# One branch instead of four on TensorE between two graph layers, and a last norm in which TensorE adds y and the shift row

**Trace summary.** How to read it: one execution, slowest core, us unless ns; L and a number is a source line. 1 busy time by engine, 2 the same in 40 slices (tenths; PEclk the granted TensorE clock), 3 DMA queues, 4 the chain that set the end, 5 groups by cost and what they waited for, 6 DMA issues and landing times.

```text
span 2856.3 us, 35302 instructions
## 1 busy us (share of the span) xinstructions
PE 2239.6 (78%) x13018; PEld 1444.1 (51%) x13018; DVE 1570.8 (55%) x2582; ACT 500.8 (18%) x805; POOL 1664.6 (58%) x1781
## 2 busy tenths in 40 slices
PE   3678676777777787767778777878787999999991
PEld 2455554555554555545555555555554444455551
DVE  3566666666666666666666666666637111212117
ACT  1011111111111111111112111111114111111113
POOL 7777777777777777777777777777722000012220
PEclk7565767656777777777787888778888999999995
DMA  6233343434444444454554555555589687786641
GB/s 220 76 99 105 100 114 99 124 105 129 114 129 114 135 121 136 129 139 132 146 145 134 152 145 158 158 156 171 148 178 294 250 299 274 257 289 249 249 175 45
DMA packets 453788, 456.48 MB, mean 160 GB/s; under 512 B 160549, under 2 KB 399626, under 8 KB 453354
## 3 DMA queue, kind: packets, MB, share of 16 engines
q1 hardware_dynamic: 233694, 281.21, 29.2%
q0 software_dynamic: 53584, 109.44, 14.4%
q10 hardware_dynamic: 166332, 63.48, 9.1%
HBM read 368.88 MB, written 85.11 MB: 159 GB/s over the span
## 4 chain that ended last, share of the span: by engine, by line
PE 50%; POOL 17%; DMA 15%; issue 9%; DVE 7%; DVEq 1%; ACT 0%; POOLq 0%; SPq 0%; ACTq 0%
POOL big L714 17%; PE pb L1390 14%; DMA big<-xw,big 13%; PE pb L1493 9%; PE pb L1494 9%; PE pb L1311 8%; DVE big L903 4%; PE pb L1363 3%; PE pb L1353 2%; PE pb L1422 2%; PE pb L1369 1%; DMA big<-at 1%; PE pb L1511 1%; DVEq L838 1%; DMA xw<-big 1%
## 5 line engine op out<-in xcount | busy, mean ns | idle before, releaser
L714 POOL DMA_INDIRECT big<-xw,big x1612 | 1525.0, 946 | 493.5 <-issue 451.8
L1311 PE MATMUL pb<-big 64*128 64x512 f32 x808 | 322.2, 885 | 475.0 <-DVE big L903 473.2
L1390 PEld LDWEIGHTS pb<-big 128*128 128x128 f32 x3232 | 554.8, 267 | 227.5 <-issue 179.2
L903 DVE TENSOR_TENSOR big<-pb,big 128x512 f32<-128x512 f32 x404 | 260.3, 686 | 704.6 <-DMA big<-xw,big 695.0
L1597 ACT CAST tmp<-pb 128x784 f16<-128x784 f32 x392 | 318.3, 812 | 1646.3 <-PE pb L1363 1594.6
L1390 PE MATMUL pb<-big 128*128 128x64 f32 x3232 | 588.2, 358 | 0.4 <-DVE big L903 0.4
L829 DVE TENSOR_TENSOR big<-pb,big 128x2048 f16<-128x2048 f32 x196 | 447.7, 2284 | 0.8
L831 DVE TENSOR_TENSOR big<-pb,big 128x1568 f16<-128x1568 f32 x196 | 349.0, 1781 | 0.0
L1311 PEld LDWEIGHTS pb<-big 64*128 64x128 f32 x808 | 80.6, 244 | 506.0 <-DVE big L903 500.0
L1363 PE MATMUL pb<-big 128*128 128x98 f16 x3136 | 257.7, 238 | 37.1 <-DVE big L831 35.6
L1363 PEld LDWEIGHTS pb<-big 128*128 128x128 f16 x3136 | 237.6, 122 | 79.9 <-DVE big L831 45.9
(11 more groups left out here) (225 smaller groups left out, 1645.5 us busy)
## 6 DMA issues: line engine op xcount, KB each, us to landing
at<-tmp SPq DMA_DIRECT2D x196, 392.0 KB
big<-at SPq DMA_DIRECT2D x24, 3200.0 KB, 11.3
big<-at SPq DMA_DIRECT2D x24, 3072.0 KB, 19.7
big<-at ACTq DMA_DIRECT2D x32, 896.0 KB
big<-xw,big POOLq DMA_INDIRECT x1612
big<-in_ea SPq DMA_DIRECT2D x202, 64.0 KB
big<-at SPq DMA_DIRECT2D x13, 896.0 KB
big<-at ACTq DMA_DIRECT2D x24, 336.0 KB
```

What stands on the lines that cost most here:

```text
L714: nc.gpsimd.indirect_dma_start(gath[:, T8 * (n % NG) + t % T8, :], None, xw_d, bass.IndirectOffsetOnAxis(ap=src_i[:, t:t + 1], axis=0)).th ...
L903: nc.vector.tensor_tensor(msg[:, T8 * (n % 2) + 4 * q:T8 * (n % 2) + 4 * q + 4, :], PB[:, q, :].rearrange("p (t f) -> p t f", f=D), gath[: ...
L1311: last = nc.tensor.matmul(PB[:, q, :], ea[4 * ED * q:4 * ED * q + 4 * ED, n % NG, :], edge_w[4 * ED * q:4 * ED * q + 4 * ED, 4 * q:4 * q + ...
L1390: last = nc.tensor.matmul(PB[:, 2 + n % 2, 0:WIN], msg[:, T8 * (n % 2) + t, :], hot_win[:, T8 * (n % 2) + t, :], start=(t == 0), stop=(t = ...
```

**Timings so far.**

| what | value |
|---|---|
| time, median of 3 runs | 2859.34 us (2858.33 to 2863.21) |
| the profiled execution, its time and its span | 2858.09 us, 2856.3 us |
| TensorE matmuls busy | 2239.6 us (78%) |
| GpSimd busy | 1664.6 us (58%) |
| VectorE busy | 1570.8 us (55%) |
| ScalarE busy | 500.8 us (18%) |
| 2215 to 2500 us: TensorE busy, granted clock | 281.00 us of 285, 0.99 |
| 2500 to 2795 us: TensorE busy, granted clock | 292.61 us of 295, 1.00 |
| 2795 to 2809 us: TensorE busy, VectorE busy, granted clock | 2.94 us, 10.18 us, 0.58 |
| 2809 to 2840 us: VectorE busy, granted clock | 30.93 us of 31, 0.50 |
| last norm: starts of L1270 in three groups in a row | 2827.15, 2832.11, 2837.06 us |
| fp16 chunk of 98 products of 512 columns, first of layer 2 | 2204.80 to about 2228.7 us |

**Reference program.**

```python
# layers 0, 1, 2: edge-weighted sum; mean aggregation with two weights; degree-normalised aggregation
x = layernorm(x + L0(x)); x = layernorm(x + L1(x)); x = layernorm(x + L2(x))
# layer 3
z = tanh(segment_sum((x @ gcn_w)[src] * norm, dst) + gcn_b)
g = sigmoid(z @ gate_w + gate_b)
xl = x @ lin_w + lin_b
out = relu((1 - g) * xl + g * z)
out = (out - out.mean(0)) * rsqrt(out.var(0) + 1e-5) * bn_gamma + bn_beta
x = layernorm(x + out)          # over the 128 features of each node
```

**Patch.** On TensorE the bodies for layers 0, 1 and 2 and the one between them stand in a single branch ahead of the first chunk; the wait for `s_y` moves into it, and the fast path waits for `s_acc` instead. In the last norm TensorE copies `y` into PSUM by a product with the identity, adds the shift row by a second one, and VectorE adds the sum in PSUM to `x*k_row` in two pieces of 4 and 3 blocks. ScalarE takes the root of a group ahead of the rows of the group before it, and VectorE computes the rows of the last group. ScalarE also starts the load of `x` only once all stores of `xw` have landed.

```diff
@@ -449,55 +451,54 @@
-        def general_pe(pe, k, g_off):
+        def general_pe(pe, k):
             g = s_g[k]
             before = max(k - 1, 0)
-            with pe.If(g_off > 0):
-                if k == 3:
+            if k == 3:
...
@@ -1263,17 +1264,15 @@
             def wide(row):
                 return row.unsqueeze(1).broadcast_to([P, BT, D])
 
-            scaled_at, sum_at = [], []
             for t in range(NT + 2):
                 at_t = slice((t - 2) * BT, (t - 1) * BT)
                 if t < NT:
-                    nc.vector.tensor_tensor(blocks(x, t), blocks(x, t), wide(k_row), ALU.mult)
-                    scaled_at.append(bn_at(nc.vector.tensor_tensor(blocks(y, t), blocks(y, t), wide(b_row), ALU.add)))
+                    scaled = bn_at(nc.vector.tensor_tensor(blocks(x, t), blocks(x, t), wide(k_row), ALU.mult))
                 if t >= 2:
                     v.wait_ge(s_bn_act, t)
                     recip_at = bn_at(nc.vector.reciprocal(rstd[:, at_t], rstd[:, at_t]))
                 if 1 <= t <= NT:
-                    v.wait_ge(s_bn, sum_at[t - 1])
+                    v.wait_ge(s_bn_sum, t)
                     for b in range(BT):
                         last = nc.vector.bn_stats(stats[:, t % 2, b, :], x[:, (t - 1) * BT + b, :])
                     stats_at = bn_at(last)
@@ -1281,13 +1280,22 @@
                     v.wait_ge(s_bn, recip_at)
                     shift_at.append(bn_at(nc.vector.scalar_tensor_tensor(out=shift[:, at_t], in0=mean_var[:, at_t, 0], scalar=-1.0, in1=rstd[:, at_t], op0=ALU.mult, op1=ALU.mult)))
                 if t < NT:
-                    v.wait_ge(s_bn, scaled_at[t])
-                    sum_at.append(bn_at(nc.vector.tensor_tensor(blocks(x, t), blocks(x, t), blocks(y, t), ALU.add)))
+                    v.wait_ge(s_bn, scaled)
+                    v.wait_ge(s_bn_y, t + 1)
+                    for q, (b0, b1) in enumerate(((0, 4), (4, BT))):
+                        here = x[:, t * BT + b0:t * BT + b1, :]
+                        last = nc.vector.tensor_tensor(here, here, PB[:, 2 + 2 * (t % 3) + q, 0:(b1 - b0) * D].rearrange("p (b f) -> p b f", f=D), ALU.add)
+                    last.then_inc(s_bn_sum, 1)
                 if 1 <= t <= NT:
                     v.wait_ge(s_bn, stats_at)
                     for b in range(BT):
                         last = nc.vector.bn_aggr(mean_var[:, (t - 1) * BT + b, :], stats[:, t % 2, b, :])
                     aggr_at.append(bn_at(last))
+            v.wait_ge(s_bn, shift_at[NT - 1])
+            v.wait_ge(s_walk[4]["st0"], 16 * (NT // 2))
+            for b in range(NB - BT, NB):
+                last = nc.vector.tensor_scalar(xn[0][:, b - (NB - BT), :], x[:, b, :], rstd[:, b:b + 1], shift[:, b:b + 1], ALU.mult, ALU.add)
+            last.then_inc(s_walk[4]["xn0"], 1)
 
         @block.tensor
         def _(pe):
@@ -1462,9 +1470,9 @@
                 q += 1
 
             g_off = off(pe)
-            general_pe(pe, 0, g_off)
-
             with pe.If(g_off > 0):
+                pe.wait_ge(s_y, NCH)
+                general_pe(pe, 0)
                 for t in range(NT):
                     pe.wait_ge(s_redo["act"], 2 + 2 * t)
                     for b in range(BT):
@@ -1475,8 +1483,9 @@
                         last = nc.tensor.matmul(PB[:, 4 + b // 4, b % 4 * P:b % 4 * P + P], xnT[:, b, :], wts[:, W_R1, :], start=True, stop=True)
                     last.then_inc(s_redo["pe"], 1)
                 pe.wait_ge(s_redo["dve"], REDO_ROWS + 5 * NT)
-            general_pe(pe, 1, g_off)
-            pe.wait_ge(s_y, NCH)
+                general_pe(pe, 1)
+                general_pe(pe, 2)
+            pe.wait_ge(s_acc, NCK)
 
             def main(j, between):
                 k, q, c, nb = 2 + j // NCH, j % NCH, j % 2, width(j)
...
                 main(j, behind(j - 1, LATE))
             main(NCH - 1, behind(NCH - 2, LATE_TAIL))
             lin(NCH - 1)
-            general_pe(pe, 3, g_off)
+            with pe.If(g_off > 0):
+                general_pe(pe, 3)
             for j in range(NCH, 2 * NCH - 1):
                 main(j, behind(j - 1, LATE))
             tail = 2 * NCH - 1
@@ -1565,12 +1574,33 @@
             turned_z(tail)
             gate_products(tail)
 
+            def y_rows(t):
+                for q, (b0, b1) in enumerate(((0, 4), (4, BT))):
+                    nc.tensor.matmul(PB[:, 2 + 2 * (t % 3) + q, 0:(b1 - b0) * D], ident[:, :], y[:, t * BT + b0:t * BT + b1, :], start=True, stop=False)
+
+            pe.wait_ge(s_gated["zts"], NCH)
+            pe.wait_ge(S["y"], 2 * NCH)
+            pe.wait_ge(s_gated["gb"], NCH)
+            for t in range(3):
+                y_rows(t)
             pe.wait_ge(s_bn, 6)
             nc.tensor.matmul(PB[:, 0, 0:D], ones[:, :], lane_rows[:, 0, :], start=True, stop=False)
             nc.tensor.matmul(PB[:, 0, 0:D], ones[:, :], lane_rows[:, 1, :], start=False, stop=True).then_inc(s_bn_pe, 1)
             pe.wait_ge(s_bn, 12)
             nc.tensor.matmul(PB[:, 1, 0:D], ones[:, :], twice_1[:, 0, :], start=True, stop=False)
             nc.tensor.matmul(PB[:, 1, 0:D], ones[:, :], twice_1[:, 1, :], start=False, stop=True).then_inc(s_bn_pe, 1)
+            def shift_row(t):
+                pe.wait_ge(s_bn, 16)
+                for q, (b0, b1) in enumerate(((0, 4), (4, BT))):
+                    last = nc.tensor.matmul(PB[:, 2 + 2 * (t % 3) + q, 0:(b1 - b0) * D], ident[:, :], bn_row[:, 1, :].unsqueeze(1).broadcast_to([P, b1 - b0, D]), start=False, stop=True)
+                last.then_inc(s_bn_y, 1)
+
+            for t in range(3):
+                shift_row(t)
+            for t in range(3, NT):
+                pe.wait_ge(s_bn_sum, t - 2)
+                y_rows(t)
+                shift_row(t)
 
         @block.scalar
         def _(act):
@@ -1583,6 +1613,8 @@
                         act.wait_ge(s_rowst[t % 2], 16 * (t // 2))
                     nc.scalar.copy(xwS[:, T8 * (t % 2) + 4 * q:T8 * (t % 2) + 4 * q + nb, :], PB[:, 2 * (t % 2) + q, 0:nb * P].rearrange("p (b n) -> p b n", n=P)).then_inc(s_rowev, 1)
 
+            for h in range(2):
+                act.wait_ge(s_rowst[h], 16 * TURNS[h])
             act.wait_ge(s_const, 2)
             act.dma_start(x[:, 0:NB - 1, :], x_d[0:(NB - 1) * P, :].rearrange("(b p) f -> p b f", p=P)).then_inc(s_in["x"], 16)
             act.dma_start(x[0:LAST, NB - 1, :], x_d[(NB - 1) * P:N, :]).then_inc(s_in["x"], 16)
@@ -1780,8 +1812,9 @@
                 at_t = slice(t * BT, t * BT + BT)
                 act.wait_ge(s_bn, aggr_at[t])
                 nc.scalar.activation(rstd[:, at_t], mean_var[:, at_t, 1], ACT.Sqrt, bias=eps_ln[:, 1:2]).then_inc(s_bn_act, 1)
-                act.wait_ge(s_bn, shift_at[t])
-                rows(4, t, t % 2, t // 2)
+                if t > 0:
+                    act.wait_ge(s_bn, shift_at[t - 1])
+                    rows(4, t - 1, (t - 1) % 2, (t - 1) // 2)
 
 
 def layout(a):
```

More of the change, by code:

```diff
@@ L329, in build @@
         s_bn_pool = sem("bn_pool")
+        s_bn_y = sem("bn_shifted_y")
+        s_bn_sum = sem("bn_summed")
         block = ctx.enter_context(nc.Block())
@@ L450, in loads @@
             return 48 if k == 0 else 32
-        def general_pe(pe, k, g_off):
+        def general_pe(pe, k):
             g = s_g[k]
             before = max(k - 1, 0)
-            with pe.If(g_off > 0):
-                if k == 3:
[L457 to L466, removed]
-                    if k == 0:
[L468 to L500, removed]
@@ new lines, in general_pe @@
+            if k == 3:
+                for q in range(NCH):
+                    pe.wait_ge(s_w3["lo"], q + 1)
+                    if q >= 2:
+                        pe.wait_ge(s_redo["dve"], REDO_WALK + 3 * NT + q - 1)
+                    for b in range(CB * q, min(CB * q + CB, NB)):
+                        for part_of in range(2):
+                            last = nc.tensor.matmul(PB[:, 2 + q % 2, (b - CB * q) * P:(b - CB * q + 1) * P], parts_of[3][part_of][:, b, :], ident16[:, :], start=(part_of == 0), stop=(part_of == 1))
+                    last.then_inc(s_redo["pe"], 1)
+                pe.wait_ge(s_redo["dve"], REDO_WALK + 3 * NT + NCH)
@@ new lines, in general_pe @@
+            with pe.Fori(0, NH) as n:
+                if k == 0:
+                    pe.wait_ge(g["in"], before * NH * loads(k) + n * loads(k) + loads(k))
+                    for q in range(2):
+                        last = nc.tensor.matmul(PB[:, q, :], ea[:, 0, :], edge_w[:, 4 * q:4 * q + 4, :], start=True, stop=True)
+                    last.then_inc(g["ew"], 1)
+                    pe.wait_ge(g["msg"], 2 * n + 2)
+                else:
+                    pe.wait_ge(g[f"gathered{k}"], n * (16 * T8) + 16 * T8)
+                pe.sem_inc(s_seen, 1)
+                with pe.Fori(0, NB) as b:
+                    pe.wait_ge(g["hot"], before * NH * NB + n * NB + b + 1)
+                    pe.wait_ge(g["sum"], before * NH * NB + n * NB + b)
```

(21 more changed lines are left out.)

**Effect.** New time over old: 0.9956, so close to no change.

The changed kernel takes 2848.32 us (median of 7 runs, 2845.03 to 2851.54) against 2861.08 us before (7 runs, 2858.33 to 2863.21). The ratio is 0.9956, 95% interval 0.9944 to 0.9967, so it is 12.8 us faster by the medians. The profiled execution has a span of 2843.2 us against 2856.3 us.

The account below looks back on a forecast made before the run. The prediction took TensorE as busy nearly throughout from layer 2 to the last norm, and VectorE as binding that norm. From 2859.3 us, gains of 7 + 5.5 = 12.5 us gave 2847 us, range 2839 to 2855.

Parts of the forecast that it names:

- 7 us from passing one branch instead of four between layers 1 and 2: TensorE's join between layers 1 and 2: the aggregation starts near 2197.5 us, 7 us earlier (5 to 9).
- 5.5 us in the last norm: Last norm: 6 us for seven groups, 2 lost in the first group, 2 gained at the end, 0.5 lost on stores.
- the even split of that gap: TensorE's 12.93 us gap between layers 1 and 2, shared out as about 3 us a jump and some for the flag.
- a shift of the dense part reaches the end: From layer 2 to the last norm TensorE is busy nearly all the time, so the whole 7 us shift reaches the end.
- 0.85 forecast: Each last-norm group on VectorE: the shift row's addition goes, about 1.0 us, less some 0.15 us: 0.85 us saved.
- The sum from PSUM in two pieces: VectorE in the last norm: reading the sum from PSUM in two pieces costs some 0.15 us more a group.
- 2 us forecast: First group of the last norm: 2 us taken back because TensorE's clock is mostly half there.
- 3.0 us a group: TensorE's new products in the last norm: about 3 us a group at full clock, 6 us at half clock.
- 6 less 2, or 4 us: Seven groups of the last norm: 6 us saved on VectorE, less 2 us for the first group at half clock.
- 2 us less 0.5 us: Kernel's end: last root first and rows on VectorE save about 2 us; last two stores landing together cost 0.5 us.
- The prediction's way to a slower kernel: TensorE at half clock, 6 us a group, sums waiting 3 us, one jump costing four: 2867 us; chance of slower 0.04.
- The later load of x: Load of x behind the stores of xw: priced at nothing, since GpSimd's own address work holds the first gathers back.

**Why the prediction was right, and where a step of it was not.**

The prediction said 2847 us, from 2859.3 us before, by two gains: 7 us from passing one branch instead of four between layers 1 and 2, and 5.5 us in the last norm. Measured was 2848.32 us against 2861.08 us, 12.8 us less. The two places were right. That the total came within 0.3 us is in part luck, as terms of the sum missed by about 1 us and more either way.

**The main cause of the first half is a block of instructions that TensorE no longer has to load.** Between layers 1 and 2 TensorE stood idle for 12.93 us, and stands idle for 6.89 us now. With this merging alone the kernel was 5.9 us faster (2855.68 against 2861.62 us). During the idle time of the kernel before, the instruction queue moved two blocks of about 16 KB, 6 us apart; with one branch it moved one; with TensorE's branch left out altogether it moved none, the idle time was 0.27 us and the kernel took 2849.14 against 2859.43 us. The load of a block stalls TensorE for about 6.3 us here, at a time when the loads of the adjacency matrix keep all DMA engines busy. A block that comes while TensorE still has work costs nothing: one came 3 to 4 us behind the first product of the next layer in each of these kernels.

**The step that failed is the even split of that gap, "about 3 us a jump and some for the flag".** There is no price per branch: one branch alone costs about 6.5 us, four cost 12.6 us, and reading the flag adds under 0.3 us. Nor did the split give the 7 us that were forecast: three jumps at 3 us are 9 us, and 7 us are 2.3 us a jump. That 7 us came out near the 6.05 us measured is luck: what went was one of two blocks, and no run shows a unit of 2 or 3 us. The branch that stands alone between layers 2 and 3, in both kernels, does not give its price either: the idle time there is 3.65 us before and 3.64 us after, and the profile puts it down to a load of the matrix.

**The wait for the rows was not priced at all, and it would have eaten the whole gain.** Ahead of the next layer TensorE waited until VectorE had finished all rows of layer 1; the change moves this wait into the branch that is jumped over. It ends 6.0 us after TensorE's last product, just as long as the first block's load takes, so in the kernel before the one hid the other. With the wait taken out and the four branches kept, the idle time stayed at 12.62 us and the time at 2860.83 against 2861.62 us. With one branch and the wait kept ahead of it the idle time was 12.48 us, and the time 2859.11 against 2861.62 us, no difference clear of the spread. Only both together gave the 6 us. Either half alone would have been read as a failure.

**That a shift of the dense part reaches the end** held: from the first product of layer 2 to VectorE's last row ahead of the batch norm it took 593.55 us before and 593.41 us after.

**The main cause of the second half is one VectorE addition of 1.08 us less in each of the seven groups of the last norm**, which TensorE now does. The last norm was forecast at 5.5 us. With it alone the kernel was 6.7 us faster (2854.93 against 2861.62 us), and in the trace of the whole change it gave 6.3 us, composed otherwise than forecast:

- A group went from 4.96 to 4.02 us, 0.94 us against 0.85 forecast. The sum from PSUM in two pieces costs 0.06 us more than the one from SBUF, not 0.15. That is 6.6 us for seven groups.
- The first group waits 2.39 us for TensorE's shift row, 2 us forecast. TensorE runs there at half clock (granted 0.50), and VectorE's first sum starts 3.46 us after the first of these products; later TensorE needs 3.0 us a group for twice that many columns, as forecast, at a granted clock of 1.00, and VectorE waits no more.
- The stretch of the seven groups is 5.45 us shorter, not 6 less 2, or 4 us. The reciprocal of group 5 had waited 1.57 us for a root that stood behind rows on ScalarE; with the root first it waits 0.37 us.
- The column sums ahead of the norm are 0.73 us shorter, since TensorE, kept busy with y, had a granted clock of 0.82 instead of 0.58. This gain was not forecast.
- The end behind the last statistics was forecast to save 2 us less 0.5 us and saved 0.1 us. This term failed. The last rows, which VectorE now computes, waited 2.63 us for the store of group 4, whose tile they share. With a tile of their own they were done 2.6 us earlier, but the end was only 0.6 us shorter (9.8 us): the store of group 5 goes first and waits for ScalarE's rows of groups 4 and 5, 2.79 us each, which holds the last group's store by 1.1 us, and the last stores then come closer together and take 1 us longer to the end.

The prediction's way to a slower kernel needed TensorE at half clock through all seven groups. It did not last: once the shift rows began, TensorE was busy without a break for 7.5 us, at a granted clock of 0.50 up to 2807 us, and from 2809 to 2815 us the granted clock was 1.00.

**The later load of x** was priced at nothing, as GpSimd's own address work was to hold the first gathers back. The traces speak against this reason: with the later load, in two kernels, the first gather started at 44.40 and 44.70 us with 0.30 us of idle time ahead of it, and without it, in six, at 45.28 us at the earliest, after 1.03 to 4.75 us of idle time. Whether this reaches the end stays open. The two other parts alone give 12.6 of the 12.8 us, each with some 3 us of uncertainty. TensorE's last product ahead of the join started at 2190.77 and 2194.65 us with the later load, and anywhere from 2191.40 to 2196.34 us without it, so the 0.63 us by which the stretch up to the join is shorter in the profiled execution are no evidence of it.

**What to carry to other kernels.**

Idle time on an engine that ends in no wait, next to branches, is to be read against the instruction queue in the same stretch: count the blocks that were loaded there, not the branches. A load of instructions and a wait that run side by side hide each other, so each has to be priced with the other taken away, and both have to go before a gain shows. When the last pieces of work are shared out between engines, follow the stores too: the order in which they are issued and the tile they read decide the end.

**What the runs showed of the hardware that was not expected.**

- A block of instructions that a branch has to load cost TensorE 6.0 to 6.6 us with the DMA engines full: the packet started about 4 us after the branch could be taken and 2.7 us ahead of the next product. Whether it is faster with the DMA engines idle was not tried.
- The block behind it, loaded 3 to 4 us after TensorE had begun its next products, cost no idle time.
- Reading a flag from SBUF into a TensorE register added at most 0.27 us of idle time; part of it may lie under the product of 0.76 us ahead of it.
- Filling an idle TensorE with 6.45 us of copies into PSUM ahead of the small products on the critical path delayed the first of them by under 0.5 us, and made the path 0.73 us shorter: the granted clock over the 14 us was 0.82 instead of 0.58.
